# One state product for all heads, first inverses on ScalarE's queue, and a clearing moved to the next stage

**Trace summary.** How to read it: one execution, slowest core, us unless ns; L and a number is a source line. 1 busy time by engine, 2 the same in 40 slices (tenths; PEclk the granted TensorE clock), 3 DMA queues, 4 the chain that set the end, 5 groups by cost and what they waited for, 6 DMA issues and landing times. The chain is left out here.

```text
span 2038.6 us, 37233 instructions
## 1 busy us (share of the span) xinstructions
PE 1058.0 (52%) x13509; PEld 820.0 (40%) x13509; DVE 1001.7 (49%) x2499; ACT 678.3 (33%) x1772; POOL 731.4 (36%) x898
## 2 busy tenths in 40 slices
PE   5588820540007677378810005999990404514998
PEld 4366610530005455255500004899880202202676
DVE  5477739789912222377550000011111776776886
ACT  4366510340001111155500003555550202202998
POOL 4355548418500000243117771000006755732332
PEclk8678755895555655565655557999995657757999
DMA  8422399693055553332002224777761101100001
GB/s 237 152 94 107 124 138 187 130 204 57 21 115 125 136 132 85 107 109 89 35 26 73 70 72 150 215 220 227 212 186 49 31 21 31 34 8 11 22 27 37
DMA packets 332724, 209.26 MB, mean 103 GB/s; under 512 B 143010, under 2 KB 299812, under 8 KB 332452
## 3 DMA queue, kind: packets, MB, share of 16 engines
q1 hardware_dynamic: 305140, 183.78, 33.7%
q0 software_dynamic: 8192, 16.79, 2.9%
q10 hardware_dynamic: 19248, 6.79, 1.9%
HBM read 132.97 MB, written 74.32 MB: 102 GB/s over the span
## 5 line engine op out<-in xcount | busy, mean ns | idle before, releaser
L1424 DVE TENSOR_TENSOR ex_ys<-ex_yp,ex_pack 128x256 f32<-128x256 f32 x71 | 30.1, 425 | 433.3 <-PE ex_yp L1474 433.3
L1541 POOL DMA_INDIRECT gl_yk<-scratch_ys,gl_sl x128 | 128.3, 1002 | 40.6 <-issue 37.4
L1278 POOL DMA_INDIRECT scratch_xs<-rt_rows,rt_sl x128 | 123.2, 963 | 50.1 <-issue 36.0
L1433 ACT ACTIVATE ex_xT<-ex_xp,ex_cols 128x256 f32<-128x256 f32 x71 | 40.1, 565 | 301.6 <-PE ex_xp L1457 301.6
L1474 PEld LDWEIGHTS ex_yp<-ex_pack,ex_hT 128*128 128x128 f32 x1136 | 137.8, 192 | 3.6
L1474 PE MATMUL ex_yp<-ex_pack,ex_hT 128*128 128x128 f32 x1136 | 138.1, 275 | 0.0
L1464 PE MATMUL ex_hp<-ex_xT,ex_pack 128*128 128x256 f32 x568 | 136.2, 383 | 0.0
L1457 PE MATMUL ex_xp<-ident,ex_xin 128*128 128x128 f32 x142 | 29.0, 287 | 203.3 <-DMA ex_xin<-scratch_xs 203.3
L1662 PE MATMUL gl_main<-ident,gl_h 128*128 128x128 f32 x64 | 17.6, 435 | 221.8 <-DVE gl_h L102 221.8
L1441 ACT ACTIVATE ex_hT<-ex_hp,ex_pack 128x256 f32<-128x256 f32 x284 | 119.3, 471 | 24.6 <-PE ex_hp L1464 22.9
L669 PE MATMUL fi_F<-fi_toep,fi_vst 128*128 128x192 f32 x256 | 51.3, 347 | 124.3 <-DVEq L608 92.9
(11 more groups left out here) (314 smaller groups left out, 3255.9 us busy)
## 6 DMA issues: line engine op xcount, KB each, us to landing
ex_pack<-in_pack SPq DMA_DIRECT2D x71, 578.0 KB, 3.8
fi_toep<-in_fir_pad SPq DMA_DIRECT2D x32, 384.0 KB, 3.6
scratch_xs<-di_zrow SPq DMA_DIRECT2D x1, 9088.0 KB, 33.8
ex_xin<-scratch_xs SPq DMA_DIRECT2D x71, 128.0 KB, 2.4
scratch_ys<-ex_ys SPq DMA_DIRECT2D x71, 128.0 KB, 2.2
fi_vwin<-scratch_v SPq DMA_DIRECT2D x16, 512.0 KB, 11.4
scratch_v<-di_vt SPq DMA_DIRECT2D x16, 256.0 KB, 2.4
scratch_k<-di_kt SPq DMA_DIRECT2D x16, 256.0 KB, 2.5
```

The source lines that it names most:

```text
L1278: pool.indirect_dma_start(out=scr["xs"], out_offset=bass.IndirectOffsetOnAxis(ap=sl[u][:, k, t:t + 1], axis=0), in_=rows[u][:, t, :], in_o ...
L1424: dve.tensor_tensor(ys[i % 2][:, :, :], y_ps[i % 2][:, 0:SUB * D].rearrange("p (s d) -> p s d", s=SUB), b2_of(i).unsqueeze(1).to_broadcast ...
L1433: act_e.activation(xT[j % 2][:, :], x_ps[j % 2][:, 0:TR], ACT.Identity, bias=cols[:, 4:5], scale=cols[:, 3:4]).then_inc(xT_ready, 1)
L1541: pool.indirect_dma_start(out=yk[m][u][:, n, t, :], out_offset=None, in_=scr["ys"], in_offset=bass.IndirectOffsetOnAxis(ap=sl[m][u][:, n, ...
```

**Starting point.**

- three timed runs: 2045.87, 2045.81, 2037.67 us
- profiled execution, its span: 2040.32 us, 2038.6 us
- mean granted clock of TensorE: 0.695
- PE, PEld busy: 1058.0, 820.0 us
- DVE, ACT, POOL busy: 1001.7, 678.3, 731.4 us
- clearing of `scratch_xs`, issue to landing: 33.8 us, 9,088 KB

**Computes.**

```python
A = jnp.where(tri_strict, -(kbc @ jnp.swapaxes(kc, -1, -2)), 0.0)
T = solve_triangular(eye - A, eye, lower=True)   # an inverse for each chunk and head
u, w = T @ vc, T @ kbc

def step(S, inp):                                # one chunk of 32 rows, per batch and head
    q_i, k_i, u_i, w_i = inp
    attn = jnp.where(causal, q_i @ jnp.swapaxes(k_i, -1, -2), 0.0)
    u_adj = u_i - w_i @ S
    o_i = q_i @ S + attn @ u_adj
    return (S + jnp.swapaxes(k_i, -1, -2) @ u_adj, o_i)
# then FIR paths, gates, rms norm and Wo; then the mixing, top-2 routing and the experts
```

**Patch.** Three things are done. The clearing of `scratch_xs` leaves the first stage; ScalarE's queue sends it in the second stage, behind the store of VectorE's second block of inverses, and waits for it at the stage's end. The inverses of the first turn are issued by ScalarE's queue, chunk by chunk with a semaphore for each chunk and group, before ScalarE's own work in the third stage; the sync queue loads k, attention and v ahead of kT and qT. And k^T u', which was 16 products of 32 x 32 by 32 for each chunk and group (one for each batch and head), becomes four products of 32 x 128 by 128; the blocks across heads that this makes as well are zeroed by a mask, with which VectorE multiplies on its copy of S from PSUM. GpSimd makes the mask at the stage's start.

```diff
@@ -182,8 +182,6 @@
             sp.sem_inc(x_in, PAIRS - 1)
 
             sp.wait_ge(consts, 1)
-            sp.dma_start(scr["xs"].rearrange("(p a) d -> p a d", p=P), zrow[:, :].unsqueeze(1).to_broadcast([P, NTL * TR // P, D])).then_inc(zst, 16)
-
             for b in range(BATCH):
                 sp.dma_start(scr["v"][b, 0:WIN, :], zrow[0:WIN, :]).then_inc(zst, 16)
             with sp.Fori(0, PAIRS) as i:
@@ -205,7 +203,7 @@
                         sp.wait_ge(ready, nth(i, u, 0, 1) + (2 if ready is at_ready else 0))
                         sp.dma_start(rows(name, u), src[u][:, :, :, :].rearrange("p t h c -> p (t h c)")).then_inc(stored, 16)
             sp.wait_ge(stored, 16 * STORES * (PAIRS + 1))
-            sp.wait_ge(zst, 16 * (BATCH + 1))
+            sp.wait_ge(zst, 16 * BATCH)
 
         @block.gpsimd
         def _(pool):
@@ -478,6 +476,7 @@
         oc = sb("oc", [P, WIN, D])
         mx, sm = sb("mx", [P, NT * H]), sb("sm", [P, NT * H])
         gain = sb("gain", [P, H])
+        zrow = sb("zrow", [P, D])
         GP = 2
         SHARE = BATCH // GP // 2
         first = {"pool": 0, "dve": SHARE}
@@ -485,6 +484,7 @@
         um = {e: [sb(f"um_{e}{m}", [P, CH, CH]) for m in range(2)] for e in ("pool", "dve")}
         pr = {e: sb(f"pr_{e}", [P, CH * CH // 4 + CH]) for e in ("pool", "dve")}
         F = [pb(f"F{n}", [P, 2, 512]) for n in range(2)]
+        zero_ready, filled = sem("zero_ready"), sem("filled")
         win_in, own, pown, toep_in = sem("win_in"), sem("own"), sem("pown"), [sem(f"toep_in{n}") for n in range(TB)]
         down, fir_summed = sem("down"), sem("fir_summed")
         vst_ready, fir_done, fir_read, exps, prb, pw_out, pw_in, oc_out = (
@@ -554,6 +554,7 @@
 
         @block.gpsimd
         def _(pool):
+            pool.memset(zrow[:, :], 0.0).then_inc(zero_ready, 1)
             for m in range(2):
                 pool.sem_inc(mats_out["pool"][m], 16)
             with pool.Fori(0, SHARE // 2) as j:
@@ -651,6 +652,10 @@
                     act_e.activation(X[:, t, :], X[:, t, :], ACT.Identity, bias=res["minus_mean"][:, t:t + 1]).then_inc(centred, 1)
                 act_e.wait_ge(solved[e], k + 1)
                 act_e.dma_start(scr["T"][first[e] + k], um[e][k % 2][:, :, :].rearrange("p a b -> p (a b)")).then_inc(mats_out[e][k % 2], 16)
+                if n == 3:
+                    act_e.wait_ge(zero_ready, 1)
+                    act_e.dma_start(scr["xs"].rearrange("(p a) d -> p a d", p=P), zrow[:, :].unsqueeze(1).to_broadcast([P, NTL * TR // P, D])).then_inc(filled, 16)
+            act_e.wait_ge(filled, 16)
             act_e.wait_ge(centred, NT)
             for e in ("pool", "dve"):
                 for m in range(2):
@@ -674,6 +679,9 @@
 def delta_rule(nc, scr, res):
 
 
+
+
+
     with ExitStack() as ctx:
         sb, pb, sem = tensors(nc, ctx, "dr")
         GB = 4
@@ -689,18 +697,33 @@
         oo = rings("oo", [P, CPT, D])
         R, us = each("R", [P, D]), each("us", [P, D])
         S = each("S", [D, GB, D])
+        same_head = sb("same_head", [D, GB, H, DH])
         SP_ = pb("SP", [P, GB, 512])
         A = [pb(f"A{g}", [P, 512]) for g in range(PAIR)]
         O = [pb(f"O{g}", [P, CPT, D]) for g in range(PAIR)]
         per = lambda name: [sem(f"{name}{g}") for g in range(PAIR)]
-        zeroed, pe_waits = sem("zeroed"), sem("pe_waits")
+        zeroed, pe_waits, cleared, masks = sem("zeroed"), sem("pe_waits"), sem("cleared"), sem("masks")
+        first_t = [[sem(f"first_t{g}{c}") for c in range(CPT)] for g in range(PAIR)]
         ks_done, r_ready, ua_done, us_ready, sp_done, s_ready, o_done, o_ready = (
             per(n) for n in ("ks_done", "r_ready", "ua_done", "us_ready", "sp_done", "s_ready", "o_done", "o_ready"))
-        t_loads, loads, stored = ([[sem(f"{n}{m}{g}") for g in range(PAIR)] for m in range(2)] for n in ("t_loads", "loads", "stored"))
+        loads, stored = ([[sem(f"{n}{m}{g}") for g in range(PAIR)] for m in range(2)] for n in ("loads", "stored"))
+        t_loads = per("t_loads")
         block = ctx.enter_context(nc.Block())
         T_LOADS, LOADS = 16 * GB * CPT, 16 * (2 + 3 * GB)
         quad = lambda b: slice(b * CH, (b + 1) * CH)
         head = lambda h: slice(h * DH, (h + 1) * DH)
+
+        def inverses(eng, k, g, c, b, loaded):
+            at_ = (k * PAIR + g) * GB + b
+            p0 = (at_ % 2) * 64 + c * 16
+            eng.dma_start(tT[k][g][quad(b), c, :, :], scr["T"][at_ // 2, p0:p0 + 16, :].rearrange("x (j i) -> j x i", i=CH)).then_inc(loaded, 16)
+
+        @block.gpsimd
+        def _(pool):
+            pool.memset(same_head[:, :, :, :], 0.0).then_inc(cleared, 1)
+            pool.wait_ge(cleared, 1)
+            for h in range(H):
+                pool.memset(same_head[head(h), :, h, :], 1.0).then_inc(masks, 1)
 
         @block.sync
         def _(sp):
@@ -708,20 +731,13 @@
                 t, m = tile % TPS, tile % 2
                 b0 = (tile // TPS * PAIR + g) * GB
                 cols = slice(t * P, (t + 1) * P)
-                for name, dst in (("kT", kT), ("qT", qT)):
-                    sp.dma_start(dst[m][g][:, :, :], scr[name][b0:b0 + GB, :, cols].rearrange("b d n -> d b n")).then_inc(loads[m][g], 16)
                 for b in range(GB):
                     for name, dst in (("k", kk), ("attnT", aT)):
                         sp.dma_start(dst[m][g][quad(b), :, :], scr[name][b0 + b, :, cols].rearrange("(c j) x -> j c x", c=CPT)).then_inc(loads[m][g], 16)
                     rows = scr["v"][b0 + b, WIN + t * P:WIN + (t + 1) * P, :]
                     sp.dma_start(vv[m][g][quad(b), :, :], rows.rearrange("(c j) x -> j c x", c=CPT)).then_inc(loads[m][g], 16)
-
-            def load_inverses(k, g):
-                for b in range(GB):
-                    at_ = (k * PAIR + g) * GB + b
-                    for c in range(CPT):
-                        p0 = (at_ % 2) * 64 + c * 16
-                        sp.dma_start(tT[k][g][quad(b), c, :, :], scr["T"][at_ // 2, p0:p0 + 16, :].rearrange("x (j i) -> j x i", i=CH)).then_inc(t_loads[k][g], 16)
+                for name, dst in (("kT", kT), ("qT", qT)):
+                    sp.dma_start(dst[m][g][:, :, :], scr[name][b0:b0 + GB, :, cols].rearrange("b d n -> d b n")).then_inc(loads[m][g], 16)
 
             def store(tile, g):
                 t, m = tile % TPS, tile % 2
@@ -735,11 +751,11 @@
                     if tile >= 2:
                         sp.wait_ge(o_done[g], tile - 1)
                     load(tile, g)
-                    if tile == 0:
-                        load_inverses(0, g)
                 if tile == 1:
                     for g in range(PAIR):
-                        load_inverses(1, g)
+                        for b in range(GB):
+                            for c in range(CPT):
+                                inverses(sp, 1, g, c, b, t_loads[g])
                 if tile >= 2:
                     for g in range(PAIR):
                         store(tile - 2, g)
@@ -755,8 +771,8 @@
             pe.wait_ge(zeroed, 1)
 
             def tile_in(k, g, t):
-                if t == 0:
-                    wait_apart(pe, t_loads[k][g], T_LOADS, pe_waits)
+                if t == 0 and k == 1:
+                    wait_apart(pe, t_loads[g], T_LOADS, pe_waits)
                 wait_apart(pe, loads[t % 2][g], LOADS * (k * (TPS // 2) + t // 2 + 1), pe_waits)
 
             def of_state(k, g, n):
@@ -784,6 +800,8 @@
                     tile_in(k, g, 0)
                 else:
                     pe.wait_ge(r_ready[g], LAST * k + n)
+                if k == 0 and n < CPT:
+                    wait_apart(pe, first_t[g][n], 16 * GB, pe_waits)
                 for h in range(H):
                     for b in range(GB):
                         given = vv[0][g][quad(b), 0, head(h)] if n == 0 else R[g][quad(b), head(h)]
@@ -794,10 +812,9 @@
 
                 t, c = n // CPT, n % CPT
                 pe.wait_ge(us_ready[g], CPS * k + n + 1)
-                for h in range(H):
-                    for b in range(GB):
-                        ins = pe.matmul(SP_[head(h), b, g * D + h * DH:g * D + (h + 1) * DH], kk[t % 2][g][quad(b), c, head(h)], us[g][quad(b), head(h)],
-                                        start=(n == 0 and g == 0), stop=(n == LAST - 1), skip_group_check=True)
+                for b in range(GB):
+                    ins = pe.matmul(SP_[:, b, g * D:(g + 1) * D], kk[t % 2][g][quad(b), c, :], us[g][quad(b), :],
+                                    start=(n == 0 and g == 0), stop=(n == LAST - 1), skip_group_check=True)
                 ins.then_inc(sp_done[g], 1)
 
             def within(k, g, n):
@@ -847,8 +864,9 @@
 
             def state(k, g, n):
                 dve.wait_ge(sp_done[g], LAST * k + n + 1)
-                dve.tensor_copy(S[g][:, :, :], SP_[:, :, g * D:(g + 1) * D]).then_inc(s_ready[g], 1)
-
```

(7 more changed lines are left out.)

**Effect.** Faster: a run takes 2.8% less time than it did.

| | before | after |
|---|---|---|
| median of four runs | 2043.22 us | 1985.01 us (1981.15 to 1986.29) |
| ratio, 95% interval | 1 | 0.9715, 0.9688 to 0.9743 |
| profiled execution, its span | 2040.32 us, 2038.6 us | 1984.19 us, 1982.5 us |

A forecast was written before the change was run, and what follows sets the result against it. Bounds: sync queue in the first stage, VectorE's solves in the second, load issue at the third's start, TensorE in its loop. Sum: 2,044 - 20 - 16 - 3 + 1 = 2,006 us, range 1,993 to 2,024.

The forecast's parts named there:

- Clearing out of the first stage, 20 us less: First stage, bound by the sync queue: taking the clearing out of that queue should save about 20 us.
- Clearing under the second stage's solves, 0 to 4 us: Second stage: a transfer of some 34 us should hide under VectorE's two remaining solves, charged 0 to 4 us.
- Start of the third stage, 16 us less: Start of third stage, bound by load issue: two queues side by side let group 1 follow directly, about 16 us less.
- The loop, -3 us give or take 12: Third stage's loop, paced by TensorE: wider products add up to 0.24 us sixty times, fewer instructions save; -3 us, give or take 12.
- The masked copy: VectorE's copy of S in the third stage's loop: with the mask it costs what the plain one did.
- The strongest way to a slower kernel: Loop: four batches' products run serially, about 1.7 us instead of 0.42, sixty times, ending near 2,085 us; chance of slower 0.04.

**Why the prediction was wrong.**

The main cause of the gain is the loop of the third stage, which went from 217.8 to 176.7 us, 41 of the 56 us between the two traces. Before, TensorE waited there for its instructions. They come in blocks of 16 KB, 256 instructions, one about every 4 us in both kernels; with k^T u' joined over the heads, four products in place of 16, the loop needs 42 blocks instead of 54. With the product by heads (and the plain copy of S) put back alone, the loop took 212.5 us with 54 blocks, and the kernel 2017.61 us, 1.5% of the time (0.9862 less 0.9715), or 30 us, more. That the count of instructions decides is shown by experiment; that the delivery of the blocks is behind it is read from the trace, where 46 of 49 gaps of TensorE over 0.3 us end 1.2 to 1.65 us after such a block has landed.

- **Clearing out of the first stage, 20 us less: right.** The first stage ended 23 us sooner, because VectorE's wait of 19.75 us went and the borders of v issued in 10.19 us instead of 41.12. With the clearing put back alone the kernel took 2012.24 us, 25 us more than with it moved.
- **Clearing under the second stage's solves, 0 to 4 us: right.** VectorE was busy for 23.97 of 25 us with the DMA engines full, and the stage took 1.3 us less than before. What the forecast didn't see is that ScalarE's next store then took 31.26 us to issue; ScalarE had that time to spare there.
- **Start of the third stage, 16 us less: wrong.** The forecast took the issue of a single queue, 0.53 us a DMA, as the limit and let the second queue issue at the same rate. In the trace after, the DMA engines were full (share 1.22 to 1.31), each of ScalarE's issues took 1.12 us, and ScalarE, which has to copy the first u', was held by its own 32 issues until 36 us behind the stage's start. Both groups ran after 37.9 us instead of 35.3. The part still pays: with the first inverses back on the sync queue, and the loads in their old order, the kernel took 1993.66 us, 8 us more by the ratios; TensorE then waited 17.9 us in the loop for the loads of later tiles, against 2.3 us after the change.
- **The loop, -3 us give or take 12, and 41 us measured: this is the step that failed.** It took TensorE's own work to set the pace and priced the product by that, 0.42 us for 32 records against 0.66 us for eight; the gaps between instructions were taken as a rest worth some 17 us. The wide product even took longer than priced, 0.81 us at the granted clock of 0.5 at which the 0.42 and 0.66 were read (0.50 us at 1.0), but the loop wasn't bound by it. Before, 56.1 of 217.8 us were gaps of PE that end on no event, nearly all at borders of 256 instructions, whatever line they cut. TensorE time saved there turned into longer gaps: between four products over 32 columns and four over 128, PE was busy for 14.5 us less, its gaps grew by 13.4 us, and the loop changed by 2 us. Fewer instructions did shorten it.

The masked copy cost VectorE what the plain one did, as forecast: it was busy for 58.0 us in the loop before and 58.3 after. The two misses ran against each other, 38 us more from the loop and 19 us less from the stage's start, so the total is nearer to the forecast than its worst term.

Two rivals were tried on that. The granted clock did rise, from 0.56 to 0.74, but with 16 products over all 128 columns it was 0.66 and the loop took 215.6 us, and with four products over 32 columns (which leave out three quarters of the state's update) it was 0.56 and the loop took 178.4 us: count decides, and clock and columns, which rose together, move it by 2 to 3 us. The order of the loads isn't the main cause either, since with the product alone put back, and the new order kept, the loop took 212.5 us.

The strongest way to a slower kernel was that the four batches' products run one after the other. They didn't: eight records of 372 ns each in the median were done in 0.81 us, not in the 1.7 us of that rival. The Trainium skill, in "TensorE: Matmul & The Clock Gate", part 3 on packing small matmuls, says that small products at different tile positions of the array run concurrently; this trace agrees, with those numbers.

The Trainium skill's page "Runtime: NRT & Kernel Launch", section "Instruction fetch mechanics", says that instructions come in 16 KiB blocks of 256 and that crossing into the next is "mostly hidden". The trace agrees on the block and differs on the cost: gaps of 0.47 to 2.72 us stand at borders of the kernel before, and such gaps came to 56.1 of the loop's 217.8 us.

Two things stay open. What sets the 4 us a block was not tried: a packet was under way for 1.1 to 1.2 us of them in the median, and the DMA engines were at a share of 0.46 and 0.52 in the two loops. And the rule isn't the whole loop: with the product of the state and q left out as well, it should have taken about 161 us and took 171.9, with waits for loads 10.5 us longer. That these waits are the whole difference is argued; no run took the loads away. The three parts undone one at a time cost 30, 8 and 25 us, 63 together, against 58 for all; each ratio is uncertain by 4 to 7 us.

**What to carry to other kernels.**

In an unrolled stretch of small products, count the instructions before pricing the products: gaps that end on nothing, at equal counts of instructions and across unrelated lines, point to supply as the limit, and there four wider products, with a mask on a copy that is made anyway, beat sixteen exact ones. An engine that issues DMAs itself is held for as long as its issues are pushed back (36 us for ScalarE's 32 loads, 31 us for one store behind the clearing); when two queues together fill the DMA engines, the issue time of one, read alone, is no price. Clearing that nobody needs soon belongs under a stage whose DMA share is low.

**What the runs showed of the hardware.**

For a loop of small fp32 products, TensorE's instructions came at 3.9 to 4.25 us per 256, about 16 ns each, in six of the eight loops profiled; the other two, at 4.4 and 4.5 us, were those with long waits for loads. Between the gaps TensorE could go through them faster: the 256 that start at 651.17 us of the kernel before were done 2.1 us later, and the next began at 655.99. With the same four products, over 128 columns at a granted clock of 0.74 and over 32 columns at 0.56, the loop took 176.7 and 178.4 us, so 14.5 us more or less of TensorE's busy time, and the clock with it, made 2 us.
